# A two-layer transformer block on one core: routing re-ordered in rounds 5 to 7, and places, block table, pads and results dealt out in finer pieces between expert blocks

## The chip, the core and the metric

The kernel runs on one core of a Trainium2 chip. The metric is the device time of one launch in microseconds, the median of several runs. Instructions run on five engines, each in its own program order: PE (TensorE, matrix products), DVE (VectorE), ACT (ScalarE), POOL (GpSimd) and SP (SyncE, which only issues transfers). They wait for each other by semaphores.

## What is computed

Four sequences (batches) of 512 tokens with 128 features pass two layers. Cut to what matters:

```
x = x + L0_xcond(layernorm(x), ctx, ctx, tau, delta)    # 16 heads over 77 context rows
x = x + L0_ffn(layernorm(x))                            # low rank, gelu
x = x + L1_xcond(layernorm(x), ctx, ctx, tau, delta)
x = x + L1_ffn(layernorm(x))                            # 8 experts, the best 2 of each token

# L1_ffn
probs = softmax(x_flat @ gate_w.T);  topk_probs, topk_idx = top_k(probs, 2)
hidden = relu(einsum('th,ehf->tef', x_flat, w1) + b1)
all_out = einsum('tef,efh->teh', hidden, w2) + b2
y = sum(all_out[topk_idx] * topk_probs)
```

## The kernel before

**Rounds and steps.** One round is the attention of one batch in one layer: rounds 0 to 3 are layer 0, rounds 4 to 7 layer 1. A round has 8 steps; each issues the scores and the exponentials of two heads, and beside them pieces of other work: the maxima of the next round (items `a`, L1208 on TensorE and L953 on VectorE, in two PSUM buffers `mring`), their transposition (`mt`, L1340), values (L1232), and the end of the round before: normalising (`nt`, `norm`), the output product (`bt`, `ot`, `o`, L1241) and the residual (`resid`, L934). `ends_at(r)` says in which steps `ot`, `o` and `resid` stand. `round_step` builds the list of a step.

**Order.** All items stand in one list, `SCHEDULE`. PE, DVE and ACT each walk through the whole list and issue their part of each item, so its order is the program order on all three. POOL and SP have lists of their own, written out at the end of their blocks.

**Routing.** The tokens of a batch are routed in stages, put into steps by `ROUTE_AT`: `stats` (layer-norm statistics, DVE L901 and L904, then four small instructions on POOL, L664 to L683, ending in `ln_shift`), `tile 0` to `tile 3` (ACT L852, normalised rows into `xm`), `transpose` (PE L1197, ACT L858), `logits` (PE L1256, DVE L1046), `exp` (ACT L861), `choose` (DVE L1055 to L1077, in four parts), `count` (PE L1266) and `place` (DVE L1086 to L1094, which ends in `slots`, the row of every token in the table of sorted rows). Then POOL scatters the batch's rows with 8 indirect transfers (`scatter_rows`, L658). Batches 0 and 1 are phase 0, batches 2 and 3 phase 1.

**Table and pads.** `block_table(phase, part)` (DVE L1103 to L1136) works out which expert owns each block of 128 rows. Part 0 begins with the counts `pad_at`; with them SP writes 128 pad rows behind each of the 8 experts' regions (`pad_experts`, L486 and L487). The last part ends with `blk_row` (L1136), by which SP loads a block's rows (`load_block`, L591 and L593). The first load of a phase waits for all pads, all scatters and the table of its phase; any load waits until the block 7 before it has been weighed.

**Blocks.** 48 expert blocks, 24 a phase. For each: its rows are transposed (PE L1273, copied by DVE L1141), the expert's first weights copied (DVE L1146), first product (PE L1280), relu (ACT L873), second product (PE L1288), bias (DVE L1151, L1152), weighing (ACT L865) and an indirect transfer of the results by POOL (`send_results`, L739). The bias step of a block waits until the results of the block 8 before it have landed. The list `LATE` says what stands between the blocks: the routing of batch 2 (`B2`) and batch 3 (`B3`), and the block tables.

The lists of SP and POOL around the change:

```
pad_experts(sp, 0, range(EXPERTS))            # SP
for n in range(PADS_AT): load_block(n)        # PADS_AT = 17
pad_experts(sp, 1, range(EXPERTS))
for n in range(PADS_AT, RESULTS_AT): load_block(n)

norm(13); scatter_rows(0); norm(14)           # POOL
scatter_rows(1); norm(15)
for t in range(TILES): scatter_rows(2, t); send_results(t)
for t in range(TILES): scatter_rows(3, t); send_results(4 + 2 * t); send_results(5 + 2 * t)
```

(`norm(12 + b)` is POOL's part of the routing statistics of batch b.)

Of the kernel before, what the change touches and what calls it, by code (L numbers as in the profile page):

```python
# [26 lines left out]
def tiles_of(r, tiles):  # L27
# [95 lines left out]
def tiles_routed(b, *tiles):
    return [("route", "tile %d" % t, b) for t in tiles]


LATE = [("values", LAST, 3), ("evac", LAST, 1), *tiles_routed(B2, 0, 1, 2, 3),
        ("nt", LAST, 1), ("norm", LAST, 1), ("table", 0, 1), ("bt", LAST), ("ot", LAST), ("route", "transpose", B2),
        ("o", LAST), ("route", "logits", B2), ("table", 0, 2), ("resid", LAST), ("route", "stats", B3), ("route", "exp", B2),
        ("warm", 1), ("table", 0, 3), ("first rows",), *blocks(0), ("route", "choose 0", B2), ("route", "choose 1", B2),  # L130
        *blocks(1), ("route", "choose 2", B2), ("route", "choose 3", B2), *blocks(2), ("route", "count", B2),
        *tiles_routed(B3, 0, 1), *blocks(3), ("route", "place", B2), *tiles_routed(B3, 2, 3), *blocks(4),
        ("route", "transpose", B3), *blocks(5), ("route", "logits", B3), *blocks(6), ("route", "exp", B3),
        *blocks(7), ("route", "choose 0", B3), *blocks(8), ("route", "choose 1", B3), *blocks(9), ("route", "choose 2", B3),
        *blocks(10), ("route", "choose 3", B3), *blocks(11), ("route", "count", B3), *blocks(12), ("route", "place", B3),
        *blocks(13), ("table", 1, 0), *blocks(14), ("table", 1, 1), *blocks(15), ("table", 1, 2), *blocks(16), ("table", 1, 3),
        *blocks(*range(17, 40)),
# [27 lines left out]
def pixart_blocks(nc, io, out):  # L165
# [3 lines left out]
    with ExitStack() as ctx:  # L169
# [339 lines left out]
        def _(sp):  # L509
# [116 lines left out]
        def _(pool):  # L626
# [117 lines left out]
            scatter_rows(0)  # L744
            norm(3 * BATCH + 2)
            scatter_rows(1)
            norm(3 * BATCH + 3)
            for t in range(TILES):
                scatter_rows(2, t)
                send_results(t)  # L750
            for t in range(TILES):
                scatter_rows(3, t)
                send_results(TILES + 2 * t)
                send_results(TILES + 2 * t + 1)
            for n in range(3 * TILES, BLOCKS):
                send_results(n)
# [139 lines left out]
        def _(dve):  # L896
# [138 lines left out]
            def route(stage, b):  # L1035
# [44 lines left out]
                elif stage == "place":  # L1080
# [9 lines left out]
                    wait_drained(dve, "rc", b)  # L1090
                    for k in range(TOPK):
# [4 lines left out]
            def block_table(phase, part):  # L1096
# [23 lines left out]
                else:  # L1120
# [365 lines left out]
```

How the kernel before makes its waits and increments, by code:

```python
        def wait_full(eng, *u):  # L397
            banks, full, drained, i, turn = place_of(u)
            eng.wait_ge(full[i], turn + 1)
# [1 line left out]
        def wait_drained(eng, *u):  # L402
            banks, full, drained, i, turn = place_of(u)
            eng.wait_ge(drained[i], turn + 1)
# [1 line left out]
        def wait_bank(eng, *u):  # L407
            banks, full, drained, i, turn = place_of(u)
            if turn:
                eng.wait_ge(drained[i], turn)
# [17 lines left out]
        def wait_x(eng, n):  # L429
            kind, b = n // BATCH, n % BATCH
            if kind == 0:
                eng.wait_ge(x_in[b], 16)
            elif kind == 1:
                wait_drained(eng, "o", b)
            elif kind == 2:
                wait_drained(eng, "fo", b)
            else:
                wait_drained(eng, "o", BATCH + b)
# [8 lines left out]
        def wait_xn(eng, n):  # L448
            eng.wait_ge(xn_done[n in ON_VECTOR], norms_of(n in ON_VECTOR, n))
# [8 lines left out]
        def wait(eng, semaphore, value):  # L459
            if not isinstance(value, int) or value > 0:
                eng.wait_ge(semaphore, value)
# [6 lines left out]
        def k_sources(eng, l):  # L469
            eng.wait_ge(k_hi_rep, 32 * (l + 1))
            eng.wait_ge(k_lo_rep, 16 * (l + 1))
            if l == 0:
                eng.wait_ge(delta_rep, 32)
# [7 lines left out]
        def pad_experts(eng, phase, experts):  # L482
            eng.wait_ge(pads_known, phase + 1)
            for e in experts:
                at_row = eng.value_load(pad_at[0:1, phase, e:e + 1], min_val=0, max_val=PHASES * PHASE_ROWS - 128)
```

## Time and profile before

| | us |
|---|---|
| median of 3 runs | 371.27 |
| lowest, highest | 370.12, 373.43 |
| the profiled execution | 373.3 |
| its span in the profile | 371.0 |
| busy: PE, DVE, ACT, POOL | 293.3, 208.4, 196.7, 142.0 |

The span is what the profile's times count from, 0 to 371.0 us. Around it lie 2.3 us of the profiled execution's own time. "Busy" is the time in which an engine has an instruction in work. In a row of the timeline the first number is the start and the second the duration of the instruction or run of equal instructions (x says how many); the bracket holds the idle time before it and who ended it.

### The profile page before, as it was taken

Reading aid. Unit: us, or ns where it says so; the run is one execution under the profiler, and the core shown is the slowest. Engines: PE = TensorE matmul, PEld = TensorE weight load, DVE = VectorE, ACT = ScalarE, POOL = GpSimd, SP = SyncE. Lnnn points to the kernel's source line nnn. Section 1 sums busy time; section 2 is a strip of 40 time slices with the busy share of each in tenths; the row PEclk is TensorE's granted clock in tenths of the full one; section 3 lists DMA queues with packets and bytes.
Section 4 is the critical chain, followed back from the end, with each engine's and each line's share of the span. In section 5 each row is a group of like instructions: output and inputs, shape, how many; then the busy total and the mean of one; then the engine's idle time right before and its main releaser. Section 6 shows DMA issues by size and latency. Waiting matters only on the chain.

```text
span 371.0 us, 7082 instructions
## 1 busy us (share of the span) xinstructions
PE 293.3 (79%) x1784; PEld 199.4 (54%) x1784; DVE 208.4 (56%) x729; ACT 196.7 (53%) x481; POOL 142.0 (38%) x187
## 2 busy tenths in 40 slices
PE   8877889979776687888989787197886799999950
PEld 3344345433433343543536344096785799998950
DVE  7686534764527348654574775464574455556622
ACT  7214567557575250266767764045654377776650
POOL 4663340133123206031010377406617775454450
PEclk9999989999999589589999999779997699999995
DMA  7421202018700201120200012212203332442314
GB/s 250 145 86 51 88 4 88 27 32 329 327 1 2 87 2 57 36 87 7 87 4 0 5 57 85 76 41 73 78 27 109 111 92 76 125 137 70 102 44 170
DMA packets 19697, 30.36 MB, mean 82 GB/s; under 512 B 4354, under 2 KB 12586, under 8 KB 19370
## 3 DMA queue, kind: packets, MB, share of 16 engines
q1 hardware_dynamic: 16618, 23.89, 19.3%
q0 software_dynamic: 2608, 5.67, 4.4%
q10 hardware_dynamic: 432, 0.35, 0.3%
q8 instruction: 16, 0.26, 0.3%
q14 instruction: 23, 0.19, 0.2%
HBM read 15.54 MB, written 8.91 MB: 66 GB/s over the span
## 4 chain that ended last, share of the span: by engine, by line
PE 57%; DVE 18%; issue 7%; ACT 6%; SPq 5%; DMA 4%; POOL 2%; DVEq 1%; ACTq 0%; POOLq 0%
PE mring L1280 11%; PE sc L1288 10%; PE nd L1232 7%; PE sc L1219 6%; PE mring L1208 5%; DVE maxima L953 5%; PE ring L1197 3%; SPq L487 2%; PE ring L1333 2%; PE sc L1304 2%; DVE xn L913 2%; SPq L486 2%; PE ring L1241 2%; ACT probs L769 2%; PE ring L1348 2%
## 5 line engine op out<-in xcount | busy, mean ns | idle before, releaser
L769 ACT ACTIVATE probs<-sc 77x512 f32<-77x512 f32 x128 | 68.4, 589 | 39.0 <-PE sc L1219 38.8
L873 ACT ACTIVATE probs<-mring,e_b 128x128 f32<-128x128 f32 x192 | 55.0, 368 | 54.2 <-PE mring L1280 53.5
L953 DVE TENSOR_REDUCE maxima<-mring 128x4 f32<-128x308 f32 x128 | 56.3, 474 | 40.6 <-PE mring L1208 37.5
L1280 PE MATMUL mring<-xs,hid 128*128 128x128 f32 x384 | 54.9, 289 | 9.1 <-DVE hid L1146 9.1
L739 POOL DMA_INDIRECT results<-probs,goes_to x48 | 47.5, 990 | 32.8 <-ACT probs L865 26.4
L1280 PEld LDWEIGHTS mring<-xs,hid 128*128 128x128 f32 x384 | 49.5, 201 | 11.7 <-DVE hid L1146 11.6
L1288 PE MATMUL sc<-w,probs 128*128 x384 | 54.8, 288 | 0.8 <-ACT probs L873 0.7
L664 POOL TENSOR_SCALAR ln_var<-ln_mv 128x4 f32<-128x4 f32 x16 | 3.7, 231 | 131.3 <-DVE ln_mv L904 131.1
L1208 PE MATMUL mring<-ka,qs 128*128 128x308 f32 x128 | 43.0, 388 | 13.1 <-DVE maxima L953 11.1
L1219 PE MATMUL sc<-qs,ka 128*77 128x512 f32 x128 | 49.1, 459 | 3.3 <-ACT probs L769 3.3
L1288 PEld LDWEIGHTS sc<-w,probs 128*128 128x128 f32 x384 | 48.7, 199 | 2.3 <-issue 1.5
L658 POOL DMA_INDIRECT sorted_rows<-hid,slots x32 | 31.3, 978 | 36.8 <-DVE slots L1094 28.0
L1208 PEld LDWEIGHTS mring<-ka,qs 128*128 128x128 f32 x128 | 25.4, 203 | 36.1 <-DVE maxima L953 23.8
L1232 PE MATMUL nd<-probs,vm 128*32 128x512 f32 x256 | 34.1, 603 | 3.6 <-ACT nds L795 2.8
L1219 PEld LDWEIGHTS sc<-qs,ka 128*77 128x77 f32 x128 | 17.7, 153 | 18.8 <-ACT probs L769 14.2
L1146 DVE COPY hid<-w 128x512 f32 x48 | 20.5, 428 | 6.6 <-issue 1.8
L865 ACT ACTIVATE probs<-probs,hid 128x128 f32<-128x128 f32 x48 | 19.9, 415 | 2.4 <-DVE probs L1152 2.3
L1141 DVE COPY xs<-sc 128x128 f32<-128x128 f32 x24 | 7.0, 291 | 22.9 <-PE sc L1273 22.8
L1304 PE MATMUL sc<-zeros 128*128 128x512 f32 x28 | 16.2, 709 | 1.5 <-DVE zeros L1175 1.5
L1141 DVE COPY xs<-nd 128x128 f32<-128x128 f32 x24 | 7.0, 290 | 17.5 <-PE nd L1273 17.5
L1197 PE MATMUL ring<-ident,xn 128*128 128x128 f32 x48 | 9.1, 322 | 7.9 <-DVE xn L913 6.4
L650 POOL CAST ka<-ks 32x308 fp32r<-32x308 f32 x28 | 12.6, 451 | 7.2 <-PE sc L1219 4.1
(141 smaller groups left out, 408.4 us busy)
## 6 DMA issues: line engine op xcount, KB each, us to landing
qs<-qh SPq DMA_DIRECT2D x16, 256.0 KB, 2.4
w<-in_w SPq DMA_DIRECT2D x2, 2048.0 KB
hid<-sorted_rows SPq DMA_DIRECT2D x48, 72.0 KB, 1.9
qs<-ql SPq DMA_DIRECT2D x8, 256.0 KB, 2.3
probs<-results SPq DMA_DIRECT2D x4, 512.0 KB, 4.3
sorted_rows<-in_pad_rows SPq DMA_DIRECT2D x2, 576.0 KB, 14.6
sorted_rows<-in_pad_rows SPq DMA_DIRECT2D x16, 72.0 KB, 2.2
x<-in_x SPq DMA_DIRECT2D x4, 256.0 KB, 4.0
```

Of the source, the lines that this page charges most:

```text
L658: pool.indirect_dma_start(out=sorted_rows, out_offset=bass.IndirectOffsetOnAxis(ap=to, axis=0), in_=xm[:, b % 2, t], in_offset=None).then_ ...
L739: pool.indirect_dma_start(out=results, out_offset=bass.IndirectOffsetOnAxis(ap=goes_to[:, u:u + 1], axis=0), in_=ys[:, u], in_offset=None) ...
L769: nc.scalar.activation(probs[0:CTX, g % PROB_SLOTS], sc[0:CTX, g % SC_BANKS], ACT.Exp).then_inc(exp_done, 1)
L873: ins = nc.scalar.activation(ht[:, u % 2, i], mring[:, u % 2, 128 * i:128 * i + 128], ACT.Relu, bias=e_b1[:, bass.ds(e[u] * FF_BLOCKS + i, ...
L953: drains(nc.vector.tensor_reduce(maxima[:, r % 2, t, c::GROUPS], src, AX.X, ALU.max), "a", r, i)
L1146: nc.vector.tensor_copy(w1_own[:, u % 2], w1[:, bass.ds(e * FF, FF)]).then_inc(w1_copied, 1)
L1208: fills(nc.tensor.matmul(bank("a", r, i)[:, 0:PER_GROUP * CTX], qs[:, r % Q_SLOTS, c, 128 * t:128 * t + 128], ka[:, r % KA_SLOTS, c], star ...
L1219: nc.tensor.matmul(sc[0:CTX, g % SC_BANKS], ka[:, r % KA_SLOTS, c, CTX * j:CTX * j + CTX], qs[:, r % Q_SLOTS, c], start=True, stop=True).t ...
L1232: ins = nc.tensor.matmul(nd[32 * j:32 * j + 32], vm[:, b, c, j], probs[:, (HEADS * r + PER_GROUP * c + j) % PROB_SLOTS], start=(c % 2 == 0 ...
L1280: ins = nc.tensor.matmul(mring[:, u % 2, 128 * i:128 * i + 128], w1_own[:, u % 2, 128 * i:128 * i + 128], xs[:, u % 2], start=True, stop=True)
L1288: ins = nc.tensor.matmul(sc[:, u % 2, 0:DIM], ht[:, u % 2, i], w2[:, bass.ds(e * FF + i * DIM, DIM)], start=(i == 0), stop=(i == FF_BLOCKS ...
L1304: nc.tensor.matmul(sc[:, 0], zeros[:, 0:128], zeros[:], start=True, stop=True)
```

## The change

Six things change; the arithmetic stays, but for two more warming products.

1. `ends_at`: in round 2 `ot`, `o` and `resid` move from steps 4, 5, 5 to 5, 6, 7, in round 5 to 5, 6, 6.
2. `ROUTE_AT`: the stages of batches 0 and 1 stand in other steps. Statistics of batch 0 one step later, choosing split and one to two steps earlier, counting and placing one to two steps earlier; the first part of table 0 two steps earlier; the statistics of batch 2 behind it.
3. `place` becomes `place 0` and `place 1`, and the last part of `block_table` becomes two parts. In `LATE` they stand between different blocks, and so do the other stages of batches 2 and 3.
4. Three products keep TensorE warm before the first rows, not one.
5. SP writes the eight pads of phase 1 one by one, each followed by a block's rows.
6. POOL scatters the first two tiles of batch 1 ahead of batch 2's norm, sends results 0 and 1 ahead of the scatters of batch 2 and results 6 to 8 ahead of those of batch 3.

```diff
+ROUTE_AT = {(5, 7): [("stats", 0)], (6, 0): [("tile 0", 0), ("tile 1", 0)], (6, 1): [("tile 2", 0), ("tile 3", 0)],
...
 def ends_at(r):
-    return (4, 5, 5) if r % BATCH >= BATCH - 2 or r > BATCH else (5, 6, 7)
+    return (4, 5, 5) if r % BATCH == BATCH - 1 or r == ROUNDS - 2 else (5, 6, 6) if r == BATCH + 1 else (5, 6, 7)
...
+TILE_STAGES = ("tile 0", "tile 1", "tile 2", "tile 3")
...
+        ("table", 0, 3), ("table", 0, 4), ("warm", 3), ("first rows",), *blocks(0), *routed(B2, "choose 0", "choose 1"), *blocks(1),
...
-            pad_experts(sp, 1, range(EXPERTS))
-            for n in range(PADS_AT, RESULTS_AT):
+            for e in range(EXPERTS):
+                pad_experts(sp, 1, (e,))
+                if PADS_AT + e < PHASE_BLOCKS:
+                    load_block(PADS_AT + e)
+            for n in range(PHASE_BLOCKS, RESULTS_AT):
                 load_block(n)
...
             scatter_rows(0)
+            scatter_rows(1, 0, 1)
             norm(3 * BATCH + 2)
-            scatter_rows(1)
+            scatter_rows(1, 2, 3)
             norm(3 * BATCH + 3)
+            send_results(0)
+            send_results(1)
             for t in range(TILES):
                 scatter_rows(2, t)
-                send_results(t)
+                send_results(2 + t)
+            for n in range(6, 9):
+                send_results(n)
             for t in range(TILES):
                 scatter_rows(3, t)
-                send_results(TILES + 2 * t)
-                send_results(TILES + 2 * t + 1)
-            for n in range(3 * TILES, BLOCKS):
+                send_results(9 + 2 * t)
+                send_results(10 + 2 * t)
+            for n in range(17, BLOCKS):
                 send_results(n)
...
-                elif stage == "place":
+                elif stage == "place 0":
...
                     wait_drained(dve, "rc", b)
+                elif stage == "place 1":
                     for k in range(TOPK):
...
-                else:
+                elif part == 3:
                     V.tensor_scalar(blk_f[:, 2], blk_f[:, 0], float(EXPERTS - 1), None, ALU.min)
...
                     chained(V.tensor_tensor(blk_f[:, 2], blk_f[:, 2], digit, ALU.mult))
+                else:
                     chained(V.tensor_reduce(turn_f[:, t0:t1], blk_f[:, 2].rearrange("p (t u) -> p t u", u=UNROLL), AX.X, ALU.add))
```

VectorE from round 5, step 5, to round 6, step 5, before. `x<-ring,xb` is the residual, `maxima` the maxima of round 7, BN_STATS and BN_AGGR the routing statistics (of batch 0, then of batch 1), `rden` and `otok` the normalising of round 5, `lmax` the logits:

```order
L934 TENSOR_TENSOR x<-ring,xb 128x512
L953 TENSOR_REDUCE maxima<-mring 128x4 x3
L901 BN_STATS ln_stats<-x 128x6 x4
L904 BN_AGGR ln_mv<-ln_stats 128x2 x4
L953 TENSOR_REDUCE maxima<-mring 128x4 x9
...
L953 TENSOR_REDUCE maxima<-mring 128x4 x2
L934 TENSOR_TENSOR x<-ring,xb 128x512
L901 BN_STATS ln_stats<-x 128x6 x4
```

The same stretch now:

```order
L948 TENSOR_TENSOR x<-ring,xb 128x512
L967 TENSOR_REDUCE maxima<-mring 128x4 x6
L915 BN_STATS ln_stats<-x 128x6 x4
L918 BN_AGGR ln_mv<-ln_stats 128x2 x4
L967 TENSOR_REDUCE maxima<-mring 128x4 x6
...
L1069 TENSOR_REDUCE rsum<-expl 128x4
...
L1076 TENSOR_TENSOR equal<-hid 128x256
L967 TENSOR_REDUCE maxima<-mring 128x4 x2
```

The statistics of batch 0 moved behind three more maxima, and the first two parts of its choosing (`rsum` to `equal`) moved ahead of the last two maxima of round 7.

GpSimd from the scatters of batch 0 on, before (`sorted_rows` are scatters, `ln_var` to `ln_shift` a norm, `results` the results of one block):

```order
L658 DMA sorted_rows<-hid,slots 20480x144 x8
L664 TENSOR_SCALAR ln_var<-ln_mv 128x4
...
L683 TENSOR_SCALAR ln_shift<-ln_scaled 128x4
L658 DMA sorted_rows<-hid,slots 20480x144 x8
L664 TENSOR_SCALAR ln_var<-ln_mv 128x4
```

And now:

```order
L667 DMA sorted_rows<-hid,slots 20480x144 x12
L673 TENSOR_SCALAR ln_var<-ln_mv 128x4
...
L692 TENSOR_SCALAR ln_shift<-ln_scaled 128x4
L667 DMA sorted_rows<-hid,slots 20480x144 x4
L673 TENSOR_SCALAR ln_var<-ln_mv 128x4
```

Four of the eight scatters of batch 1 moved ahead of the norm of batch 2.

SyncE between the rows of block 16 and those of block 17, before:

```order
L593 DMA hid<-sorted_rows 128x144
L486 TENSOR_LOAD pad_at
L486 ISA x2
L487 ISA
L487 DMA sorted_rows<-in_pad_rows 16x1152
L486 TENSOR_LOAD pad_at
```

And now:

```order
L493 DMA sorted_rows<-in_pad_rows 16x1152
L597 TENSOR_LOAD blk_row
L597 ISA x2
L599 ISA
L599 DMA hid<-sorted_rows 128x144
L492 TENSOR_LOAD pad_at
```

A load of a block's rows (`hid<-sorted_rows`, blocks 17 to 23) moved in behind each of the first seven pads.

## Rows read from the trace of the kernel before

**Rows 1.** Windows: stretch, its us, busy us and instructions by engine, PEclk, DMA share, GB/s:

```profile
239.20:290.00 50.80, 38.42 (x285) 35.50 (x285) 27.39 (x119) 24.58 (x84) 22.76 (x23) 0.87 0.23 69
```

**Rows 2.** Chain of waits, 224 to 240 us: start, us, what:

```profile
224.03 0.11 DVE pad_at L1103
...
234.29 2.13 DMA sorted_rows<-in_pad_rows
...
237.14 1.91 DMA hid<-sorted_rows
...
239.19 0.46 PE sc L1273
```

**Rows 3.** Timeline of POOL, from the scatters of batch 0 on:

```profile
222.47 0.23 POOL L664 TENSOR_SCALAR ln_var<-ln_mv 128x4 f32<-128x4 f32 x1
...
224.19 0.23 POOL L683 TENSOR_SCALAR ln_shift<-ln_scaled 128x4 f32<-128x4 f32 x1
...
233.65 0.96 POOL L658 DMA_INDIRECT sorted_rows<-hid,slots  x1 [0.30 <-issue]
```

**Rows 4.** Timeline of ACT and DVE, 225 to 237 us:

```profile
225.80 1.64 ACT L852 ACTIVATE hid<-x,ln_shift,ln_rstd 128x128 f32<-128x128 f32 x4
...
236.01 0.17 DVE L1136 CAST blk_row<-blk_f 1x24 int32<-1x24 f32 x1
```

**Rows 5.** Timelines of DVE, ACT and PE, rounds 5 to 7:

```profile
189.16 0.36 DVE L904 BATCH_NORM_AGGREGATE ln_mv<-ln_stats 128x2 f32<-128x6 f32 x4
189.78 3.03 DVE L953 TENSOR_REDUCE maxima<-mring 128x4 f32<-128x308 f32 x6 [0.26 <-PE mring L1208]
...
206.09 0.15 DVE L1055 TENSOR_REDUCE rsum<-expl 128x4 f32<-128x32 f32 x1
...
209.27 0.19 DVE L1077 TENSOR_TENSOR hid<-second_at,chosen 128x32 f32<-128x32 f32 x1
...
191.67 0.88 ACT L852 ACTIVATE hid<-x,ln_shift,ln_rstd 128x128 f32<-128x128 f32 x2 [2.38 <-POOL ln_shift L683]
...
204.45 1.08 ACT L769 ACTIVATE probs<-sc 77x512 f32<-77x512 f32 x2 [1.19 <-PE sc L1219]
...
208.52 0.88 ACT L852 ACTIVATE hid<-x,ln_shift,ln_rstd 128x128 f32<-128x128 f32 x2 [1.54 <-POOL ln_shift L683]
...
196.27 0.96 PE L1256 MATMUL ring<-gate,xtm 128*128 128x8 f32 x8
```

**Rows 6.** Timelines of DVE, PE and SP, 250 to 306 us; the loads of blocks 0 to 7:

```profile
281.10 0.15 DVE L1151 CAST goes_to<-hid 128x1 uint32 x1 [2.21 <-DMA results<-probs,goes_to]
...
252.75 1.16 PE L1280 MATMUL mring<-xs,hid 128*128 128x128 f32 x8 [1.64 <-DVE hid L1146]
...
278.39 1.06 PE L1280 MATMUL mring<-xs,hid 128*128 128x128 f32 x8
...
283.04 1.50 PE L1280 MATMUL mring<-xs,hid 128*128 128x128 f32 x8 [2.44 <-DVE hid L1146]
...
290.03 0.48 PE L1273 MATMUL nd<-ident,hid 128*128 128x128 f32 x1 [3.78 <-DMA hid<-sorted_rows]
...
293.93 1.07 PE L1280 MATMUL mring<-xs,hid 128*128 128x128 f32 x8
...
305.62 1.06 PE L1280 MATMUL mring<-xs,hid 128*128 128x128 f32 x8
...
277.89 9.54 SPq L487 DMA_DIRECT2D sorted_rows<-in_pad_rows  x8
...
L593 SPq DMA_DIRECT2D hid<-sorted_rows x8: 337/338/377, 237.1 to 244.9; - x8
```

**Rows 7.** Timeline of PE, round 2: the transposes of batch 0:

```profile
83.70 0.66 PE L1197 MATMUL ring<-ident,xn 128*128 128x128 f32 x4 [1.40 <-DVE xn L913]
```

**Rows 8.** Windows, 246.6 to 293.6 us:

```profile
246.60:283.00 36.40, 28.98 (x244) 27.30 (x243) 20.31 (x94) 21.28 (x73) 17.32 (x18) 1.00 0.20 59
...
286.30:293.60 7.30, 3.57 (x17) 3.58 (x18) 2.63 (x13) 1.19 (x5) 5.60 (x6) 0.50 0.39 119
```

More of the change, by code:

```diff
@@ L120, in blocks @@
     return [("block", n) for n in which]
[L123 to L137, printed above, removed]
@@ new lines, in routed @@
+def routed(b, *stages):
+    return [("route", stage, b) for stage in stages]
+TILE_STAGES = ("tile 0", "tile 1", "tile 2", "tile 3")
+LATE = [("values", LAST, 3), ("evac", LAST, 1), *routed(B2, *TILE_STAGES),
+        ("nt", LAST, 1), ("norm", LAST, 1), ("table", 0, 1), ("bt", LAST), ("ot", LAST), *routed(B2, "transpose"),
+        ("o", LAST), *routed(B2, "logits"), ("table", 0, 2), ("resid", LAST), *routed(B3, "stats"), *routed(B2, "exp"),
+        ("table", 0, 3), ("table", 0, 4), ("warm", 3), ("first rows",), *blocks(0), *routed(B2, "choose 0", "choose 1"), *blocks(1),
+        *routed(B2, "choose 2"), *routed(B3, "tile 0", "tile 1"), *blocks(2), *routed(B2, "choose 3"),
+        *routed(B3, "tile 2", "tile 3"), *blocks(3), *routed(B2, "count"), *routed(B3, "transpose"), *blocks(4),
+        *routed(B2, "place 0"), *blocks(5), *routed(B2, "place 1"), *routed(B3, "logits"), *blocks(6), *routed(B3, "exp"),
+        *blocks(7), *routed(B3, "choose 0"), *blocks(8), *routed(B3, "choose 1"), *blocks(9), *routed(B3, "choose 2"),
+        *blocks(10), *routed(B3, "choose 3"), *blocks(11), *routed(B3, "count"), *blocks(12), *routed(B3, "place 0"),
+        *blocks(13), *routed(B3, "place 1"), *blocks(14), ("table", 1, 0), *blocks(15), ("table", 1, 1), *blocks(16),
+        ("table", 1, 2), *blocks(17), ("table", 1, 3), *blocks(18), ("table", 1, 4), *blocks(*range(19, 40)),
```

14 lines of the change are left out of this document (8 added, 6 removed).

## The prediction

> **What bounds the kernel now.** Read the stages first. From 239.2 to 290.0 us, where the first 16 expert blocks run, TensorE is busy 38.42 of 50.8 us [rows 1], and just ahead of them the chain of waits leaves it for 15 us (224.03 to 239.19) [rows 2]. Behind 293.9 it is full: six blocks take 11.69 us (293.93 to 305.62), 1.95 us each [rows 6]. So the removable time lies in two places. I call them the gate (TensorE waits for the first expert block) and the pad gap (it waits for block 17).
>
> The chain shows the gate step by step [rows 2]: the block counts of phase 0 are known at 224.03 (cast of pad_at), SyncE then issues eight pad transfers, the last lands at 236.42, the first block's rows are asked for at 237.14, land 1.91 us later, and TensorE starts at 239.19. Two other things arrive within 2 us of that landing: GpSimd's last scatter of batch 1 starts at 233.65 [rows 3], and the block table is done at 236.18 [rows 4]. A change that speeds only one of the three gains nothing at the gate.
>
> The pad gap is SyncE's queue: eight pads of phase 1 from 277.89, over 9.54 us, and only then block 17's rows; TensorE waits 3.78 us for them at 290.03, after 2.44 us at 283.04 [rows 6]. The latter goes back to VectorE waiting 2.21 us for a results transfer, which GpSimd had queued behind the scatters of batch 3.
>
> **Round 2.** The residual of batch 1 moves from step 5 to step 7, so the normalising of batch 0 no longer stands behind it; TensorE's transposes waited 1.40 us for that [rows 7]. TensorE also issues two scores ahead of the output product. I take -1.5 us; bounds 0 (the next wait, for ScalarE, takes it over) and -1.6.
>
> **Rounds 5 to 7.** The order moves choosing, counting and placing of batch 1 up by one to two steps, but its inputs get later.
> First, VectorE's statistics of batch 0 ended at 189.52, ahead of six maxima that began at 189.78 and took 0.5 us each [rows 5]. Now three of the six stand ahead of them, and the residual is 0.5 us later since two scores go before its product: 190.3 + 1.5 + 1.1 = 192.9 us. GpSimd's part took 2.15 us (189.52 to 191.67, where ScalarE had already waited 2.38) and gives 195.0. ScalarE then does in one row four tiles (1.6), four exponentials (1.9), the evacuation and the copy of the transposed tiles (1.0): 199.5, and TensorE's logits, which now stand directly behind their own transposes, start near 199.6 instead of 196.27: +3.3.
> Second, the first two pieces of choosing (1.4 of the 3.4 us between 206.09 and 209.46) go ahead of the last two maxima, for which TensorE waits to transpose: +1.4, together +4.7.
> Third, batch 1: its tiles started at 208.52 [rows 5], now at 213.2. All four (1.6) now stand ahead of two exponentials (1.0), the copy (0.5), values and logits on TensorE (about 1.9 beyond what overlaps: 217.7), two more exponentials, an evacuation and the exponential of the logits (2.0: 219.7), choosing with one normalising between its pieces (4.2: 223.9), counting (0.6) and placing (2.1). The places of batch 1 are known near 226.8 instead of 224.0: +2.8. If ScalarE and TensorE had room for all of this, two steps of 2 us would make it 220; that is the other end.
>
> **The gate.** GpSimd had batch 2's norm (222.47 to 224.42) ahead of the scatters of batch 1 [rows 3]. Now four of these scatters, which wait for the places, stand ahead of it. At 1.27 us each (eight from 224.42 to 234.61) they end at 226.8 + 0.2 + 5.1 = 232.1, and the norm, 1.95, at 234.1. ScalarE's tiles of batch 2 started at 225.80 and the table ended 10.4 us later, at 236.18 [rows 4]; ScalarE's copy for the last output product and, through it, the last residual stand behind these tiles, so this stretch moves as a whole. Without 0.9 us of waits in it that are now covered, the table is done at 234.1 + 9.5 = 243.6. Pads would have landed at 226.8 + 12.4 = 239.2, scatters near 241. The first load goes out 0.7 us behind the table: 244.3 against 237.14, +7.2. With places at 220 or 222 the same working gives 0 to +2.4, so the bounds are 0 and +8. The two added warming products and the split of the table's last part (the same instructions) run in this wait, 0.
>
> **Blocks 0 to 24.** All times now as if the first block began at 239.19. The longest pieces of routing shrink: placing (1.9 us between two blocks) made TensorE wait 1.64 us at 252.75 [rows 6], and again in batch 3. Halved, most of it fits beside a block; choosing of batch 2 is spread by one block more. I take 1.6 us by block 14 (276.8 instead of 278.39), and the first pad goes out near 278.4 instead of 277.89, since its numbers are written one block later. Results are sent ahead of batch 3's scatters, so the wait of 2.2 us goes. SyncE then alternates a pad (9.54 us for eight with the last issue 0.52: 1.29 apart) with a load (seven gaps from 237.1 to 244.9: 1.11 apart) [rows 6]: 2.40 us a pair. Load 17 lands at 281.5, load 23 at 295.9, the eighth pad at 297.2, load 24 at 299.8. Until then loads set the pace, not TensorE (2.40 against 1.95). Block 23 starts at 300.0 instead of 305.62: -5.6. What is late next is load 24, the first of phase 1, which needs all eight pads. Bounds: -3 (pairs of 2.8 us) and -7 (no wait behind block 18 beyond the last pad). Behind that nothing changes.
>
> **Sum.** -1.5 + 7.2 - 5.6 = +0.1 us. The profiled execution took 373.3 us (span 371.0), giving 373.4; it lies 2.0 above the median of 371.27, so I predict 371.4 us for the median: no change that a measurement of this kernel can tell (about 1%, 3.7 us).
>
> **Rivals.**
> A. Faster: the gate does not slip. The delays of rounds 5 to 7 are worked out from in-order queues; if ScalarE and VectorE catch up, places come at 222, the gate slips 2.4 and the sum is -1.5 + 2.4 - 5.6 = -4.7: 366.6. For it: places are two steps up in the order. Against it: ScalarE waited 2.38 us for the same statistics even when they were earlier [rows 5].
> B. Slower: TensorE at half clock from block 15 to 22. There it waits about 0.5 us of every 2.40 for rows. When it waited 2.44 and 3.78 us, the granted clock stood at 0.50 from 286.3 to 293.6 and a block took 3.6 us (290.3 to 293.93, behind a transpose of 0.27 that began at 290.03) [rows 6, 8]. Eight such blocks from 278.7 (block 15: 276.8 + 1.95) end at 307.5: +1.9 in place of -5.6, the sum +7.6: 378.9. It decides as soon as waits of 0.5 us at every block lower the clock. Against it: from 246.6 to 283.0 the clock was granted in full (1.00), with TensorE idle 7.4 of 36.4 us, the very same share, 20% [rows 8].
> The Trainium skill (TensorE: Matmul & The Clock Gate, A second HAM failure mode: psum-queue depth-cycling) says that frequent short idles between groups of products can make the clock swing between half and full. By that rule B would be the forecast; the trace disagrees for waits of up to 1.64 us.
> C. The alternating pads do nothing: load 24 stays where eight pads and seven loads in any order put it. If a pair takes 2.8 us, block 23 starts at 302.6, -3, and the sum is +2.7: 374.0.
>
> **How the numbers follow.** Forecast 0.50 (own range 368 to 375), A 0.30, B 0.07, C 0.13. The range reaches to A's far end (places at 220: -7.1, so 364) and past C to 376. Faster by over 1%: nearly all of A and 0.07 of the forecast, 0.36. Slower by over 1%: B, 0.05 each of the forecast and C, 0.17. Within 1%: 0.47.
>
> **What the changed profile would show.** Right: ScalarE's idle time ahead of the first routed tiles still over 2 us, and TensorE's logits of batch 0 later than before by about 3; batch 2's norm on GpSimd behind four scatters, the table as the last of the three at the gate; first block near 245; pads and loads alternating at 2.4 us, no wait over 1.5 us from block 15 on. Wrong: places of batch 1 before 223 (then A), a clock of 0.5 between blocks 15 and 23 (then B), or the pads' landing, not the table, ahead of the first load.

## The result, and the profile after

The changed kernel takes 377.11 us (median of 16 runs, 374.38 to 380.42). The kernel before, run beside it on the same chip, takes 373.17 (16 runs, 370.12 to 375.38), 1.9 us more than in the three runs shown ahead of the prediction. The ratio is 1.0107, 95% interval 1.0071 to 1.0142: slower by some 4.0 us (2.6 to 5.3). The forecast was 371.4 us and no change that can be told. The profiled execution took 376.11 us (span 373.8), 2.8 us more span than the one before. All ratios here compare the runs within 1.5% of their kernel's fastest; in e4 below these are 4 of 12, and its trace is of one of the other 8.

I cut the span at four points that both traces have: the starts of three instructions, and the end of SyncE's last issue of an output transfer. Each number of the table is the difference of two such times in a timeline:

| stretch | before | after | difference | forecast |
|---|---|---|---|---|
| start to the last product on `v1s`, between the layers | 133.78 | 130.37 | -3.4 | -1.5 |
| from there to the places of batch 1 (`slots`) | 90.08 | 95.12 | +5.0 | +2.8 |
| from there to the first expert block | 15.33 | 19.50 | +4.2 | +4.4 (7.2 - 2.8) |
| from there to the end of SyncE's last issue (`out`) | 129.68 | 126.70 | -3.0 | -5.6 |
| sum | 368.87 | 371.69 | +2.8 | +0.1 |

Of the kernel before, the first block's start (239.19) is in [rows 2]; the three other marks, from its timeline (start, duration, engine, line, operation, output and input, shapes):

```profile
133.78 0.39 PE L1396 MATMUL nd<-pstack,v1s 96*128 96x512 f32 x1
...
223.86 0.17 DVE L1094 CAST slots<-slot_f 128x8 int32<-128x8 f32 x1
...
367.20 1.67 SPq L601 DMA_DIRECT2D out<-x  x2
```

**Rounds 5 to 7.** The timeline of the changed kernel, ScalarE's tiles of batches 0, 1 and 2 (in brackets the idle time ahead and what ended it):

```profile
191.38 0.88 ACT L866 ACTIVATE hid<-x,ln_shift,ln_rstd 128x128 f32<-128x128 f32 x2 [2.38 <-POOL ln_shift L692]
209.31 1.65 ACT L866 ACTIVATE hid<-x,ln_shift,ln_rstd 128x128 f32<-128x128 f32 x4 [1.27 <-POOL ln_shift L692]
232.79 1.65 ACT L866 ACTIVATE hid<-x,ln_shift,ln_rstd 128x128 f32<-128x128 f32 x4 [1.38 <-POOL ln_shift L692]
```

TensorE's timeline over the same stretch:

```profile
130.37 0.39 PE L1412 MATMUL nd<-pstack,v1s 96*128 96x512 f32 x1
...
196.01 1.03 PE L1272 MATMUL ring<-gate,xtm 128*128 128x8 f32 x8 [1.31 <-ACT xtm L872]
202.56 0.60 PE L1356 MATMUL mring<-ident,maxima 128*16 128x128 f32 x4 [1.08 <-DVE maxima L967]
211.01 0.66 PE L1213 MATMUL ring<-ident,hid 128*128 128x128 f32 x4 [2.11 <-ACT hid L866]
211.43 0.70 PE L1235 MATMUL sc<-qs,ka 128*77 128x512 f32 x2
212.06 1.83 PE L1248 MATMUL nd<-probs,vm 128*32 128x512 f32 x8
213.82 1.88 PE L1272 MATMUL ring<-gate,xtm 128*128 128x8 f32 x8
```

The first tiles still wait 2.38 us for GpSimd, as in [rows 5], and batch 0's logits start at 196.01: from 130.37 that is 65.64 us, where before it was 196.27 - 133.78 = 62.49 [rows 5]. Then TensorE stands still for 2.11 us behind batch 1's tiles, and the values and logits behind it run at half speed (1.83 and 1.88 us, where the same values take 1.07 elsewhere). The windows say the same, the third number being the granted clock:

```profile
core 0: us, PE busy (x), PEclk, DMA share, GB/s
104.00:184.00 80.00, 62.93 (x294) 0.87 0.12 43
184.00:212.00 28.00, 20.17 (x120) 1.00 0.01 5
212.00:220.00 8.00, 8.00 (x36) 0.57 0.16 56
220.00:226.00 6.00, 4.49 (x32) 1.00 0.03 12
246.00:253.00 7.00, 6.40 (x27) 0.50 0.27 63
253.00:306.00 53.00, 46.50 (x378) 1.00 0.26 81
306.00:311.00 5.00, 4.13 (x23) 0.68 0.40 111
```

Before, the clock was granted in full from 184 to 226 (1.00), and stood at 0.83 from 104 to 184.

**The gate.** GpSimd's, VectorE's and SyncE's timelines:

```profile
225.94 1.00 POOL L667 DMA_INDIRECT sorted_rows<-hid,slots  x1 [6.31 <-DVE slots L1109]
...
229.77 0.96 POOL L667 DMA_INDIRECT sorted_rows<-hid,slots  x1 [0.30 <-issue]
230.80 0.23 POOL L673 TENSOR_SCALAR ln_var<-ln_mv 128x4 f32<-128x4 f32 x1
...
236.92 0.96 POOL L667 DMA_INDIRECT sorted_rows<-hid,slots  x1 [0.30 <-issue]
...
225.49 0.17 DVE L1109 CAST slots<-slot_f 128x8 int32<-128x8 f32 x1
227.78 0.36 DVE L918 BATCH_NORM_AGGREGATE ln_mv<-ln_stats 128x2 f32<-128x6 f32 x4
242.09 0.17 DVE L1152 CAST blk_row<-blk_f 1x24 int32<-1x24 f32 x1
...
226.76 9.69 SPq L493 DMA_DIRECT2D sorted_rows<-in_pad_rows  x8
243.07 2.59 SPq L599 DMA_DIRECT2D hid<-sorted_rows  x3
```

Batch 2's statistics are ready at 228.14, its norm starts behind the fourth scatter at 230.80, and the tiles at 232.79, 7.3 us behind the places (before 1.9: 225.80 [rows 4] less 223.86). The table ends at 242.26 and the first load goes out 0.81 us behind it. Before, the load followed the last pad by 2.85 us (234.29 to 237.14) [rows 2] and the last scatter by 3.49 (from 233.65) [rows 3]; by the same distances it could have gone out at 238.8 for the pads and at 240.4 for the scatters here. So the table is now the last of the three.

**The blocks.** TensorE where block 24's rows are transposed, with the products around it, and SyncE's last pad and load 24:

```profile
306.87 0.33 PE L1289 MATMUL sc<-ident,hid 128*128 128x128 f32 x1 [1.92 <-DMA hid<-sorted_rows]
307.03 1.23 PE L1296 MATMUL mring<-xs,hid 128*128 128x128 f32 x8
308.06 1.92 PE L1304 MATMUL sc<-w,probs 128*128 x8
309.76 0.42 PE L1289 MATMUL nd<-ident,hid 128*128 128x128 f32 x1
309.98 1.65 PE L1296 MATMUL mring<-xs,hid 128*128 128x128 f32 x8
...
302.05 0.54 SPq L493 DMA_DIRECT2D sorted_rows<-in_pad_rows  x1
304.92 6.23 SPq L599 DMA_DIRECT2D hid<-sorted_rows  x6
```

The waits of 3.78 and 2.44 us at blocks 17 and 15 [rows 6] are gone, and block 23 starts 62.04 us behind the first block instead of 66.43. But TensorE now waits 1.92 us for load 24, and its products behind that wait run at half speed (1.92 us instead of 1.06): 1.4 of the 4.4 us are lost again by the end (307.03 to 371.69 is 64.66 us, 305.62 to 368.87 was 63.25).

### The profile page after: what moved, and what is told of

Read it like the earlier page. It is cut to its first block, busy times and chain, and to the rows that moved or that the text cites. A ratio compares the mean times of both kernels' runs of the same rounds, so it can differ in the third digit from the quotient of the medians.

```text
span 373.8 us, 7096 instructions
## 1 busy us (share of the span) xinstructions
PE 297.8 (80%) x1788; PEld 200.7 (54%) x1788; DVE 208.2 (56%) x729; ACT 197.1 (53%) x481; POOL 142.0 (38%) x187
## 4 chain that ended last, share of the span: by engine, by line
PE 54%; DVE 18%; issue 8%; ACT 7%; SPq 5%; DMA 4%; POOL 2%; DVEq 1%; ACTq 0%; POOLq 0%
PE mring L1296 9%; PE nd L1248 8%; PE sc L1304 8%; PE sc L1235 6%; PE mring L1224 6%; DVE maxima L967 5%; PE sc L1320 2%; PE ring L1213 2%; PE ring L1349 2%; ACT probs L783 2%; PE ring L1364 2%; PE ring L1257 2%; DVE ln_stats L915 2%; DVE xn L927 2%; ACT hid L848 1%
## 5 line engine op out<-in xcount | busy, mean ns | idle before, releaser
L1235 PE MATMUL sc<-qs,ka 128*77 128x512 f32 x128 | 50.2, 468 | 2.7 <-ACT probs L783 2.6
L1248 PE MATMUL nd<-probs,vm 128*32 128x512 f32 x256 | 35.2, 621 | 3.6 <-ACT nds L809 2.8
L1320 PE MATMUL sc<-zeros 128*128 128x512 f32 x32 | 18.0, 698 | 1.5 <-DVE zeros L1191 1.5
L701 POOL TENSOR_TENSOR xb<-x,wide 128x512 f32<-128x512 f32 x12 | 15.0, 1267 | 0.1
```

The costliest lines, as they stand in the source:

```text
L1235: nc.tensor.matmul(sc[0:CTX, g % SC_BANKS], ka[:, r % KA_SLOTS, c, CTX * j:CTX * j + CTX], qs[:, r % Q_SLOTS, c], start=True, stop=True).t ...
L1248: ins = nc.tensor.matmul(nd[32 * j:32 * j + 32], vm[:, b, c, j], probs[:, (HEADS * r + PER_GROUP * c + j) % PROB_SLOTS], start=(c % 2 == 0 ...
L1320: nc.tensor.matmul(sc[:, 0], zeros[:, 0:128], zeros[:], start=True, stop=True)
```

## The experiments

All ratios are to the kernel before, run beside them on the same chip. "Places", "gate" and "blocks" are the last three rows of the table above, from each kernel's own trace.

| kernel | ratio, 95% interval | start to `v1s` | places | gate | blocks |
|---|---|---|---|---|---|
| before | 1 | 133.78 | 90.08 | 15.33 | 129.68 |
| after | 1.0107 (1.0071 to 1.0142) | 130.37 | 95.12 | 19.50 | 126.70 |
| e1 round 2 alone | 0.9967 (0.9930 to 1.0004) | 132.47 | 89.94 | 15.29 | 129.75 |
| e2 after, old rounds 5 to 7 | 0.9825 (0.9768 to 0.9882) | 130.04 | 90.68 | 15.25 | 125.85 |
| e3 alternating pads alone | 0.9868 (0.9807 to 0.9929) | 133.12 | 92.20 | 15.34 | 126.47 |
| e4 after, one tile ahead | 1.0010 (0.9954 to 1.0066) | 132.94 | 95.00 | 18.90 | 127.98 |
| e5 = e2, pads earlier | 0.9876 (0.9819 to 0.9933) | 132.66 | 89.90 | 15.37 | 125.25 |
| e6 = e2, new GpSimd order | 1.0012 (0.9973 to 1.0050) | 131.85 | 90.25 | 21.26 | 126.80 |
| e7 after, batch 0 as before | 1.0011 (0.9969 to 1.0053) | 132.36 | 90.82 | 19.55 | 126.40 |
| e8 = e2, 9 warming products | 0.9873 (0.9814 to 0.9932) | 130.90 | 90.35 | 16.56 | 124.33 |
| e9 = e5, scatters ahead | 0.9740 (0.9687 to 0.9794) | 130.04 | 90.06 | 15.36 | 121.95 |
| e10 after, tiles split | 1.0135 (1.0081 to 1.0189) | 130.37 | 94.82 | 19.50 | 126.83 |
| e11 = e2, coarse pieces | 0.9863 (0.9821 to 0.9906) | 132.51 | 89.94 | 15.37 | 125.21 |
| e12 = e2, scatters ahead | 0.9847 (0.9790 to 0.9905) | 132.79 | 90.12 | 15.29 | 125.07 |
| e13 after, statistics early | 0.9997 (0.9958 to 1.0035) | 132.86 | 91.68 | 19.52 | 127.02 |
| e14 after, choosing late | 1.0189 (1.0129 to 1.0248) | 131.97 | 96.93 | 20.53 | 126.89 |
| e15 = e9, 7 warming products | 0.9786 (0.9721 to 0.9851) | 130.80 | 89.95 | 15.34 | 122.71 |

**e1: round 2 alone.**

```diff
-    return (4, 5, 5) if r % BATCH >= BATCH - 2 or r > BATCH else (5, 6, 7)
+    return (4, 5, 5) if r % BATCH >= BATCH - 1 or r > BATCH else (5, 6, 7)
```

> The kernel before with round 2's residual moved alone. My theory: 1.4 to 1.5 us earlier by the end of layer 0 (statistics of the last batch at 99.8 instead of 101.5), and the further 2.1 us that the changed kernel gained between the layers (TensorE at half clock for 6.8 us less) follow from the same code running at another phase of the clock, so they may or may not come: total -1.5 to -3.6 us against before. Rival: that gain of 2.1 us belongs to the change and comes each time: -3.6. Rival 2: the next wait takes over, 0.

It gives 0.33% (1.2 us, interval -2.6 to +0.1), and its trace ends 1.4 us earlier. The first column of the table answers the rest: the changed kernel and the fourteen variants with this edit have the same instructions up to `v1s`, and reach it anywhere from 130.04 to 132.94. The further 2 us in the profile of after belonged to that execution, not to the change.

**e2: the changed kernel with the old rounds.** `ROUTE_AT`, round 5 of `ends_at`, `("table", 0, 0)` and this stay as before:

```diff
             scatter_rows(0)
-            scatter_rows(1, 0, 1)
             norm(3 * BATCH + 2)
-            scatter_rows(1, 2, 3)
+            scatter_rows(1)
```

> The changed kernel with rounds 5 to 7 and GpSimd's order of batch 1's scatters and batch 2's norm as before; round 2 and everything between the blocks stay changed. My theory: the whole loss is in rounds 5 to 7 and the gate (+9.3 us by the traces), the block part gains 3 to 4.4, round 2 1.5 or more: first block at 237.7 or earlier, 4 to 6 us faster than before (367 to 369 where before takes 373). Rival: the block part loses what it gains (TensorE at half clock behind block 24), and this kernel is within 1 us of before less the 1.5 us of round 2.

6.5 us faster than before, 10.5 (2.8%) faster than the changed kernel. The whole loss is in rounds 5 to 7 and the gate; the rest of the change gains, 1.5 us in round 2 and 3.8 in the blocks by the traces, 4.4 to 8.7 in all by the ratio.

**e3: alternating pads alone**, as the diff has them on SyncE, in the kernel before.

> The kernel before with pads and loads of phase 1 alternating alone (results still behind the scatters, routing in coarse pieces). My theory: the wait of 3.8 us for block 17 goes, pace 2.4 us a pair, block 23 some 3 to 4 us earlier, -3 to -4 us in all, the 2.2 us wait for the results before block 14 stays. Rival: load 24 lands no earlier than before, or block 24 waits so long that the clock falls again: 0 to -1 us.

The blocks' stretch is 3.2 us shorter, nearly all that the changed kernel gets there (3.0) and most of what e2 gets (3.8). **e11** asks the same from the other side: e2 with `LATE` in its old, coarse order.

> The version with old rounds and new blocks, with the pieces between blocks as coarse as before and the table where it was (pads alternating and results ahead as changed). My theory: the finer pieces gain nothing in the end, since load 24 waits for the pads whenever blocks 0 to 23 are done; placing in one piece makes TensorE wait 1.6 us in two places, but pads go out at the same place in the list or earlier: within 1 us of that version (0.98 to 0.985 of before). Rival: the finer pieces carry 1.6 us, as I had forecast: 1.6 us slower.

Its stretch is 125.21 against 125.85 us and the intervals of the two ratios overlap: the finer pieces gain nothing that can be told, and 0.6 us between two traces tells nothing either. The 1.6 us that I had given them would be slack ahead of load 24 anyway.

**e4: one tile instead of two ahead of batch 2's norm.**

```diff
-            scatter_rows(1, 0, 1)
+            scatter_rows(1, 0)
             norm(3 * BATCH + 2)
-            scatter_rows(1, 2, 3)
+            scatter_rows(1, 1, 2, 3)
```

> The changed kernel with one tile of batch 1's scatters (two transfers, 2.5 us) instead of two tiles ahead of batch 2's norm on GpSimd. My theory: the norm begins 2.4 us earlier (near 228.4, right behind its statistics), the tiles of batch 2 and the block table move with it, the first block starts near 242.6 instead of 244.99: 2.4 us faster than the changed kernel. Rival: the table is not what decides there, pads and scatters land within 1 us of it: 0 to -1.

The expectation missed: the gate is 0.6 us shorter, not 2.4, and the median of all twelve runs, 377.27 us, is that of the changed kernel. GpSimd's norm does start right behind its statistics, but now batch 2's tiles stand behind an evacuation on ScalarE. They begin 5.8 us behind the places (233.74 against 227.94) instead of 7.3:

```profile
233.25 0.60 ACT L809 ACTIVATE nds<-nd 128x512 f32<-128x512 f32 x1 [1.89 <-PE nd L1248]
233.74 1.64 ACT L866 ACTIVATE hid<-x,ln_shift,ln_rstd 128x128 f32<-128x128 f32 x4
```

**e6: GpSimd's new order alone, on e2.**

> The version with old rounds and new blocks, with GpSimd's new order alone put back (two tiles of batch 1's scatters ahead of batch 2's norm). My theory: with places at 220.9 the four scatters run from 221.1 to 226.2, the norm ends at 228.1 instead of 221.3, ScalarE's tiles of batch 2 start near 228.1 instead of 222.7 and the first block 4 to 5.5 us later: 4 to 5.5 us slower than that version, about half of what rounds 5 to 7 cost in all. Rival: the order costs nothing since pads and scatters end last: 0 to +1.5.

The gate is 6.0 us longer and the time 1.9% (7 us): the rival is out, and my estimate was low. With the old rounds the norm's statistics are ready ahead of the places, so it gives up the whole wait and not a part of it:

```profile
222.66 1.64 ACT L864 ACTIVATE hid<-x,ln_shift,ln_rstd 128x128 f32<-128x128 f32 x4
```

in e2 (places at 220.72) starts in e6 (places at 222.10) at 229.40.

**e7, e13, e14: which part of batch 0's new order costs.** e13 takes back the statistics and round 5's residual (the first diff); e7 besides them the tiles, the transposition and the logits, but leaves choosing, counting and placing where the change put them; e14 takes back only the place of choosing (the second diff).

```diff
-    return (4, 5, 5) if r % BATCH == BATCH - 1 or r == ROUNDS - 2 else (5, 6, 6) if r == BATCH + 1 else (5, 6, 7)
+    return (4, 5, 5) if r % BATCH >= BATCH - 1 or r > BATCH else (5, 6, 7)
-ROUTE_AT = {(5, 7): [("stats", 0)], (6, 0): [("tile 0", 0), ("tile 1", 0)], (6, 1): [("tile 2", 0), ("tile 3", 0)],
+ROUTE_AT = {(5, 6): [("stats", 0)], (6, 0): [("tile 0", 0), ("tile 1", 0)], (6, 1): [("tile 2", 0), ("tile 3", 0)],
```

```diff
-            (6, 2): ..., (6, 3): [("exp", 0), ("choose 0", 0), ("choose 1", 0)],
-            (6, 4): [("choose 2", 0), ("choose 3", 0)], (6, 5): [("stats", 1)], ...
+            (6, 2): ..., (6, 3): [("exp", 0)],
+            (6, 5): [("stats", 1), ("choose", 0)], ...
```

> The changed kernel with batch 0's part of rounds 5 and 6 as before (statistics one step earlier, residual of round 5 and tiles, transposition and logits of batch 0 in their old steps), batch 1 and GpSimd's order as changed. My theory: TensorE's logits of batch 0 come 3.3 us earlier relative to the start of round 5, as before; places of batch 1 follow by 2 to 3.3, the gate by the same, since nothing else bounds it: 2 to 3.3 us faster than the changed kernel. Rival: batch 1's norm and tiles decide, batch 0's delay is absorbed: 0 to -1.

> The changed kernel with round 5's residual and batch 0's statistics in the steps where they stood before; everything else as changed. My theory: the late statistics carry 3.3 of the 4.3 to 5.0 us that batch 0's part costs: the places of batch 1 come 91.5 to 92 us behind the last product of layer 0 (95.1 in the changed kernel, 90.1 in the kernel before), and the time is 3 us below the changed kernel's. Rival: choosing ahead of the maxima carries it, places at 94 or later, 0 to -1 us.

> The changed kernel with choosing of batch 0 whole in step 5 of round 6 as before, behind the maxima; everything else as changed. My theory: only the 1.4 us for which TensorE waited to transpose the maxima come back: places of batch 1 at 93.7 to 94 behind the last product of layer 0, -1.2 us. Rival: it carries the larger part (places at 92 or earlier, -3 us), or nothing.

e7 brings the places back to 90.82 (4.3 us), e13 to 91.68 (3.4 us, and 1.1% of the time): the statistics step carries most of it. The start of batch 1's tiles shows it without what the clock did behind them: 78.94 us behind `v1s` in the changed kernel, 76.45 in e13, 75.58 in e7, 74.74 before. So the late statistics cost 2.5 us there, and the tiles, transposition and logits of batch 0 one step later 0.9. e14 was a poor test. It left counting in step 6, so TensorE's count now waited for choosing, which stood right ahead of it, 4.68 us, and the places came 1.8 us later, not 1.2 earlier:

```profile
212.54 0.38 PE L1282 MATMUL ring<-chosen,before 128*128 128x32 f32 x2 [4.68 <-issue]
```

So what choosing ahead of the maxima costs by itself was not measured; e7 keeps it, and its tiles are 0.8 us later than before. Nor does e7 price batch 1's new order, which stays in it. Its places are 0.7 us later than before, but its clock fell behind a wait of 2.11 us (mean 0.79 from 208 to 216 us), where the kernel before had it in full. How much of the delay is clock is worked out at the end of the next section.

**e10: batch 1's tiles dealt out two and two.**

```diff
-            (6, 7): tiles_routed(1, 0, 1, 2, 3), (7, 0): [("transpose", 1)], ...
+            (6, 7): tiles_routed(1, 0, 1), (7, 0): [*tiles_routed(1, 2, 3), ("transpose", 1)], ...
```

> The changed kernel with the four tiles of batch 1 dealt out two to each of two steps, as before, instead of four in a row ahead of step 0 of round 7. My theory: TensorE's wait of 2.11 us at 211.01 shrinks to about 1.2 since the exponentials come between, and the half clock from 212 to 219 (where values took 1.83 us instead of 1.07 and logits 1.88 instead of 1.03) goes or gets shorter: places 1 to 2.5 us earlier, the gate and the end by the same. Rival: the half clock comes from the whole stretch of short waits, not from that one, and stays: within 0.5 us of the changed kernel.

Neither reading fits. TensorE waited longer for batch 1's tiles, 3.06 us, since the transposes stand behind all four, and yet kept its clock behind that wait. But in this execution the clock had fallen earlier, in a stretch that the edit does not touch: it stood at 0.57 from 198 to 202 us, and the values of that step took 1.67 us:

```profile
198.00 1.67 PE L1248 MATMUL nd<-probs,vm 128*32 128x512 f32 x8
...
213.26 0.66 PE L1213 MATMUL ring<-ident,hid 128*128 128x128 f32 x4 [3.06 <-ACT hid L866]
213.67 0.71 PE L1235 MATMUL sc<-qs,ka 128*77 128x512 f32 x2
214.31 1.06 PE L1248 MATMUL nd<-probs,vm 128*32 128x512 f32 x8
215.31 1.06 PE L1272 MATMUL ring<-gate,xtm 128*128 128x8 f32 x8
```

Batch 1's first tiles began at 210.60 (209.31 in the changed kernel), the last at 212.34, and the places came at the same distance (94.82 against 95.12).

**e5, e12, e9: what holds load 24.** e5 writes the pads' numbers earlier, e12 keeps results back behind batch 3's scatters, e9 does both.

```diff
-        ... *routed(B3, "place 0"),
-        *blocks(13), *routed(B3, "place 1"), *blocks(14), ("table", 1, 0), *blocks(15), ...
+        ... *routed(B3, "place 0"), ("table", 1, 0),
+        *blocks(13), *routed(B3, "place 1"), *blocks(14), *blocks(15), ...
```

```diff
                 scatter_rows(3, t)
-                send_results(9 + 2 * t)
-                send_results(10 + 2 * t)
-            for n in range(17, BLOCKS):
+                send_results(9 + t)
+            for n in range(13, BLOCKS):
```

> The previous best version (old order of rounds 5 to 7, new block part) with the first part of phase 1's block table, which gives SyncE the pads' places, right behind the first half of batch 3's placing instead of two blocks later. My theory: load 24, the first of phase 1, is what ends last between the blocks (issued 2.9 us behind the last pad, TensorE waits some 4 us for it). Pads start near 271 instead of 274.8, load 24 goes out with the last scatter's landing near 292 instead of 294.8: 2 to 2.8 us faster than that version (about 364). Rival: loads 17 to 23 get later between the pads and TensorE waits for them instead, or the scatters bound load 24: 0 to -1.

> The version with old rounds and new blocks and the pads in their place, with one block's results behind each tile of batch 3's scatters. My theory: there the last pad (291.92, load 24 at 294.82), not the last scatter (289.68), decides, so nothing is gained: within 0.7 us of that version. Rival: scatters decide: 2 us faster.

> The version with early pads, with GpSimd sending one block's results behind each tile of batch 3's scatters instead of two. My theory: with early pads it was the last scatter (it started 292.43, 3.5 us ahead of load 24) that let load 24 go out 57.97 us behind the first block; four sends fewer ahead of it are 4 x 1.27 less one kept at the end, 3.8 us earlier, so that the pads (last at 53.1 behind the first block, 2.9 to the load) decide: load 24 at 56, TensorE's wait of 2.6 us shrinks to about 0.6 and the clock stays: 2 to 3 us faster than the version with early pads and than the one without (about 0.975 of before). Rival: the sends held back make VectorE's bias steps of blocks 19 to 22 wait for the results buffers, as before at 281.10, and TensorE loses the same there: 0.

Load 24 leaves 58.85 us behind the first block in e2, 57.97 in e5, 59.54 in e12 and 56.04 in e9: each of the two alone leaves the other to decide, both together free it. e12 is 0.8 us slower than e2 by the ratio (the intervals overlap), and its blocks' stretch is 0.8 us shorter although load 24 leaves later: no difference that can be told, near my theory's 0.7. e5's own expectation named the pads alone and missed; its rival, the scatters, held: by the ratio e5 is no faster than e2. In e9 TensorE hardly waits for block 24 (the row at 293.38), its clock stays whole, and the blocks' stretch is 3.9 us shorter than in e2:

```profile
288.62 0.55 SPq L492 DMA_DIRECT2D sorted_rows<-in_pad_rows  x1
291.50 7.81 SPq L598 DMA_DIRECT2D hid<-sorted_rows  x7
...
293.38 0.30 PE L1286 MATMUL sc<-ident,hid 128*128 128x128 f32 x1
293.52 1.06 PE L1293 MATMUL mring<-xs,hid 128*128 128x128 f32 x8
```

e9 and e12 were timed side by side, and no run of the one (361.38 to 364.53 us) reaches those of the other (365.28 to 369.80). e9 is the fastest kernel here: 363.71 us, 2.6% under the one before (interval 2.1 to 3.1) and 3.6% under the changed one (0.974 / 1.0107).

**e8, e15: more warming products** (`("warm", 9)` on e2, `("warm", 7)` on e9, in place of `("warm", 3)`).

> The version with old rounds and new blocks, with 9 products on zeros instead of 3 ahead of the first block, so that TensorE is busy from 227.6 to about 236.1 instead of idle for 5.5 us. My theory: the first blocks then run at the full clock; blocks 0 and 1 took 2.08 us each for the first product instead of 1.06, with their transposes and half a second product some 2.4 us in all, so this is 1.5 to 2.4 us faster, or less where load 24 takes it over behind block 23: at least block 10 is 1.5 us earlier relative to the first block. Rival: the blocks' rows and weights' copies, not TensorE, set the pace there: 0.

> The version with early pads and scatters ahead, with 7 products on zeros instead of 3 ahead of the first block. My theory: with 9 of them the blocks' stretch was 1.5 us shorter (124.33 against 125.85 us) but the pads were issued 1 us more slowly and the first block came 1.3 us later; with 7 (6.2 us, ending 2.5 us ahead of the first block's rows) the first blocks run faster and the gate stays at 15.3 us behind the places: 1 to 1.5 us faster than the version without. Rival: the later gate came from the products themselves, or the clock falls in the 2.5 us left: no gain, within 0.5 us.

Neither helps. In e15 TensorE was busy until 233.9 and waited 2.18 us; behind the first transposition its products ran at half clock all the same, as in e9 without the added ones:

```profile
227.66 6.25 PE L1317 MATMUL sc<-zeros 128*128 128x512 f32 x14
236.09 0.30 PE L1286 MATMUL sc<-ident,hid 128*128 128x128 f32 x1 [2.18 <-DMA hid<-sorted_rows]
237.06 0.48 PE L1286 MATMUL nd<-ident,hid 128*128 128x128 f32 x1 [0.67 <-DMA hid<-sorted_rows]
238.03 2.08 PE L1293 MATMUL mring<-xs,hid 128*128 128x128 f32 x8 [0.50 <-DVE hid L1159]
```

In e8 the first transpositions still ran at full speed, then the clock fell all the same (0.57 from 240 to 244), and the pads took 10.61 us to issue instead of 9.65. The blocks' stretch is 1.5 us shorter than in e2, the gate 1.3 us longer. With seven products, in e15, the pads took 9.68; why they took longer with nine stays open.

## Why the prediction was off, step by step

- **Round 2, -1.5: right.** The trace of after is 1.45 us ahead at the end of round 2 (92.57 to 91.12 for the same transposes), and e1's trace ends 1.4 us earlier; its ratio alone (0.9930 to 1.0004) would not tell it from nothing.
- **Rounds 5 to 7, +2.8: missed, +5.0. The step that failed is TensorE's clock in rounds 6 and 7, which the sum put at nothing.** It took every product there at full speed and weighed half clock only for the blocks (rival B). The working by order held: batch 0's logits +3.2 (65.64 against 62.49; forecast +3.3), batch 1's tiles +4.2 (209.31 - 130.37 against 208.52 - 133.78; forecast +4.7). Between these tiles and the places I had let batch 1 win 1.9 us back (4.7 - 2.8). Where the clock stayed full, in e4, it won 1.7 (13.64 us against 15.34 before). In the changed kernel's own trace, with the clock at 0.57 from 212 to 220 us, the same stretch took 16.18. So +2.5 is order, near the forecast, and +2.5 is clock; the working stands behind this list.
- **The gate, +7.2 in all, +4.4 behind the places: right**, by size (+4.2) and by mechanism: norm behind four scatters, batch 2's tiles 7.3 us behind the places (forecast 234.1 - 226.8), the table last. Rival A (the gate hardly slips) is out.
- **Blocks, -5.6: mis-sized, -3.0.** Pads and loads alternate at 2.45 us a pair (eight pads from 284.91 to 302.05; 2.40 forecast). Load 24 was forecast to land 60.6 us behind the first block and TensorE takes it 61.88 behind, the first pad being 0.7 us later than taken (39.92 against 39.2). The other 1.4 us are the half clock behind the wait for load 24. That wait stood in the prediction as what is late next, with no price. The 1.6 us for finer pieces and the 2.2 us for the results' order were gains ahead of this wait, and e3 and e11 show that they do not reach the end.
- **Rival B (half clock at blocks 15 to 22): out.** The clock was granted in full from 253 to 306 us, with TensorE idle 6.5 of 53 us in short waits. By the rule of the Trainium skill cited in the prediction (TensorE: Matmul & The Clock Gate, A second HAM failure mode: psum-queue depth-cycling) it should have swung there; the trace disagrees for waits of up to 0.9 us at every second block. The clock fell in three other places (212 to 220, 246 to 253, 306 to 311), each behind a single wait of 1.9 to 5.3 us.
- **Rival C (374.0)** had the right size for the blocks (-3) from the wrong cause: the pairs kept their pace.
- **The range.** It ended at 376.0. With the places at +5.0 and the blocks at -3.0 the same sum gives -1.5 + 5.0 + 4.2 - 3.0 = +4.7 us, inside the measured interval (2.6 to 5.3). Places and gate together came to +9.2, past the bound of +8 that I had given them: the bounds of the places (220 to 226.8) ended at my own value on the late side, so nothing in the range stood for a slip there, by clock or otherwise.

**How much of the +5.0 is clock.** e4 has the changed kernel's order on TensorE, VectorE and ScalarE throughout, and on GpSimd up to the places of batch 1; its places are as late (95.00). But in its trace the clock fell at another place. It fell behind a wait of 1.31 us, ahead of the tiles (0.55 from 200.5 to 204 us), and stayed full behind the wait of 2.13 us, where it had fallen in the changed kernel:

```profile
199.42 1.03 PE L1272 MATMUL ring<-gate,xtm 128*128 128x8 f32 x8 [1.31 <-ACT xtm L872]
201.45 1.94 PE L1248 MATMUL nd<-probs,vm 128*32 128x512 f32 x8
...
216.00 0.66 PE L1213 MATMUL ring<-ident,hid 128*128 128x128 f32 x4 [2.13 <-ACT hid L866]
217.05 1.06 PE L1248 MATMUL nd<-probs,vm 128*32 128x512 f32 x8
...
214.30 1.65 ACT L866 ACTIVATE hid<-x,ln_shift,ln_rstd 128x128 f32<-128x128 f32 x4 [1.29 <-POOL ln_shift L692]
```

The same two stretches for the traces that bear on it. The last column is read from windows of 2 us, from 48 us behind `v1s` on:

| kernel | order of batch 1 | `v1s` to tiles of batch 1 | tiles to places | half clock, us behind `v1s` |
|---|---|---|---|---|
| before | old | 74.74 | 15.34 | none |
| e3 | old | 75.40 | 16.80 | 78 to 81 |
| e9 | old | 73.18 | 16.88 | 75 to 78 |
| after | new | 78.94 | 16.18 | 82 to 89 |
| e4 | new | 81.36 | 13.64 | 68 to 71 |
| e7 | new | 75.58 | 15.24 | 77 to 81 |
| e13 | new | 76.45 | 15.23 | 78 to 81 |

Seven more traces of the old order have no fall there up to the places; with the one before they give 74.56 to 75.34 and 15.3 us. The first stretch of after and the second of e4 ran without such a fall too: 78.94 + 13.64 = 92.58 us, 2.5 more than the 90.08 before. That is the order's part, put together from two executions; the other 2.5 us (16.18 less 13.64) is what the fall cost in after. In e4 the first stretch is 2.4 us longer, 0.8 of it already at batch 0's logits (66.48 against 65.64), the rest behind the fall. Batch 1's new order gains 1.7 us between tiles and places where neither clock fell (15.34 to 13.64), and 1.6 where both did for about as long (16.8 in e3 and e9, 15.2 in e7 and e13).

The lower clock came with the new order. All six traces that have it, or most of it (after, e4, e7, e10, e13, e14), show such a fall ahead of the places; of the eleven with the old order three do (e3, e8, e9). In the six the falls stand behind waits that the kernel before does not have: 1.31 us ahead of batch 0's logits (e4, e10, e14), 2.1 us ahead of batch 1's transposes (after, e7, e13) and the 4.68 us of e14. That these waits bring it about was not shown: the first was passed at full clock in after, the second in e4, and no profiled execution of the changed order kept its clock throughout.

## What to carry to other kernels

A routing step that waits for an input is made earlier by its place in the list only as far as the input allows: moving counting and placing up gained 1.7 us at full clock, while moving the statistics ahead of them down by one step cost 2.5, and the clock, which fell in every trace of the new order, cost 2.5 more. A sum of durations at full clock needs a term for this wherever the new order brings TensorE a new wait. Before putting transfers ahead of a small piece of arithmetic on an in-order queue, look at who waits for each; four scatters ahead of one norm cost 4.2 to 6.0 us here although in the kernel before the scatters and the pads, not the norm, were last at the gate. Where two things release the same load, relieve both: either alone shortened the blocks' stretch by 0.6 to 0.8 us, no more than e11, which relieves neither; both by 3.9.

## What the runs showed of the hardware

The same instructions take different times because TensorE's clock falls in different executions at different places. The fifteen kernels that are alike up to `v1s` arrive there between 130.04 and 132.94 us. The kernel before was timed on one chip at 369.92 us with a mean granted clock of 0.941 and at 375.36 with 0.915. A profile that is 2 us ahead in such a stretch says nothing of the change.

The length of one wait does not tell whether the clock falls. Behind 2.11 us it fell to half in the changed kernel, and behind the same wait in e4 (2.13 us), with the same instructions ahead of it, it did not. Behind 1.31 us it fell in e4 and not in the changed kernel. Behind 3.06 us in e10 it did not, and filling all but 2.18 us of the gap ahead of the first block (e15) or all but 1.70 (e8) did not keep it.
